# Output product of the experts: the partial third tile of tokens in plain float32 on two column groups

## The chip, the cores and the metric

The kernel runs on one core of one Trainium2 chip. The metric is the device time of one execution in microseconds (us). The core's engines run side by side and meet at semaphores: TensorE (PE in the rows, its weight loads PEld), VectorE (DVE), ScalarE (ACT), GpSimd (POOL), and the queue of SyncE (SP), which issues DMAs.

## What is computed

The program is a chain of stages on 4096 tokens of 256 features. The change touches one of them, a mixture of experts, which runs twice (the reference calls it with the same weights before and after the linear attention):

```
E = 32; K = 2; CF = 1.2; D = 256; F = 1024
C = int(math.ceil(T * K / E * CF))          # T = 4096, so C = 308
...
xe = jnp.zeros((E, C, D), x.dtype).at[flat_e, pos_d].add(x_rep, mode='drop')
he = jax.nn.gelu(jnp.einsum('ecd,edf->ecf', xe, w1) + b1[:, None, :], approximate=False)
ye = jnp.einsum('ecf,efd->ecd', he, w2) + b2[:, None, :]
```

Each of 32 experts takes 308 rows of 256 features, makes 1024 hidden features `he` with GELU, and makes 256 features `ye` from them. With two rounds this is 64 experts. All is float32 at the interface.

## The kernel before

`moe_experts` does one expert after another, with buffers in pairs (p = 0, 1). Its products use a split form: a float32 matrix is cut into a high part (a cast to float32r, `cut_high`) and a low part (the rest, `cut_low`), and `split_matmul` (lines 76 to 82) issues three float32r matmuls for each pair: high by high, high by low, low by high.

**TensorE**, per expert: the first product, 8 blocks f of 128 hidden features, each 2 x 3 matmuls of 308 columns into `pH`; then 6 transposes of the next expert's rows into `pX`; then the output product into `pY`. For this one the tokens are the stationary operand, in three tiles of 128, 128 and 52 tokens, the last padded to 64 with zeros. Each tile takes 8 x 3 matmuls of 256 columns, and they go to two halves of `pY` in turn, so that the third tile has to wait until the sum of the first was taken out of `pY` (`y_ready`, line 601).

**ScalarE** makes `h` by GELU from `pH`, block by block, 308 columns each, into a ring of 4 (line 639), and copies `pX` once an expert.

**VectorE**, in a fixed order per expert: for each of 8 blocks the cast `hTh` and the difference `hTl` of 308 columns (after the first block it also takes the third sum of the expert before, `take_y`, line 691); then it splits `w1s` and `xT` of the next expert; `take_y` of tile 0; the cast `w2h` of the next expert's `w2s`; `take_y` of tile 1.

**GpSimd** makes `w2l`, the low part of w2, as soon as `w2h` is cast, and stores the results. **SyncE** loads x, w1, w2 and b2 of each expert; `w2s` has one buffer, so its load waits for `w2_split`, the end of the work of GpSimd on the expert before (line 558).

Of the kernel before, what the change touches and what calls it, by code (L numbers as in the profile page):

```python
# [9 lines left out]
F32 = mybir.dt.float32  # L10
# [6 lines left out]
P = 128  # L17
# [478 lines left out]
def moe_experts(nc, tag, E, C, F, xe, ye, cst, w1, b1, w2, b2):  # L496
# [9 lines left out]
    HC = math.ceil(C / 32) * 32  # L506
    stationary = [(at_row, math.ceil(n / 32) * 32) for at_row, n in tiles]
    with ExitStack() as memory:
        ph = Phase(nc, memory, tag)

        w1s, w2s = ph.sb("w1s", [P, DK, F]), ph.sb("w2s", [P, FK, D])
        NR = 4
# [4 lines left out]
        hTh, hTl = ([ph.sb(f"hT{n}{p}", [P, FK, HC], F32R) for p in range(2)] for n in "hl")  # L517
# [11 lines left out]
        w1_loaded, w2_loaded = ph.sem("w1_loaded"), ph.sem("w2_loaded")  # L529
        b2_loaded, x_loaded = ph.sems("b2_loaded"), ph.sems("x_loaded")  # L530
# [3 lines left out]
        padded = ph.sem("padded")  # L534
# [5 lines left out]
        def _(sp):  # L540
            for s in (w1_loaded, w2_loaded, *b2_loaded):
                sp.sem_inc(s, 16)
# [3 lines left out]
            with sp.Fori(0, E // 2) as i:  # L546
                for p in range(2):
# [27 lines left out]
        def _(pe):  # L575
# [8 lines left out]
            pe.wait_ge(padded, 4)  # L584

            def expert(i, p, last_of_all=False):
# [13 lines left out]
                for j, (at_row, n) in enumerate(stationary):  # L600
                    pe.wait_ge(y_ready, after(NJ * e + max(j - 2, -1)))
                    rows = slice(at_row, at_row + n)
                    for f in range(FK):
                        if j == 0:
                            pe.wait_ge(h_split, after(FK * e + f))
                        last = split_matmul(nc, pY[0:n, j % 2, 0:D], (hTh[p][:, f, rows], hTl[p][:, f, rows]),
                                            (w2h[p][:, f, :], w2l[p][:, f, :]), f == 0, f == FK - 1)
                    last.then_inc(y_in_psum, 1)

# [9 lines left out]
        def _(act):  # L619
# [31 lines left out]
        def _(dve):  # L651
            for s in (y_ready, high_cut, w1_split, x_split, h_split):
                dve.sem_inc(s, LEAD)
            for p in range(2):
                for part in (hTh[p], hTl[p]):
                    nc.vector.memset(part[:, :, C:HC].bitcast(F32), 0.0).then_inc(padded, 1)

# [15 lines left out]
            def cut_w2(e, p):  # L673
                dve.wait_ge(w2_loaded, landed(e))
                dve.wait_ge(y_in_psum, after(NJ * (e - 1) - 1))
                cut_high(nc.vector, w2h[p][:], w2s[:]).then_inc(high_cut, 1)
# [3 lines left out]
            cut_w2(0, 0)  # L680

            def take_y(i, p, j):

                e = 2 * i + p
                if j == 0:
                    dve.wait_ge(b2_loaded[p], landed(i))
                    if not (isinstance(i, int) and i == 0):
                        dve.wait_ge(stored[p], sw_landed(i - 1, 2))
                dve.wait_ge(y_in_psum, after(NJ * e + j))
                n = tiles[j][1]  # L690
                nc.vector.tensor_tensor(yo[p][0:n, j, :], pY[0:n, j % 2, 0:D], b2s[p][0:n, :],  # L691
                                        ALU.add).then_inc(y_ready, 1)

            def expert(i, p, last_of_all=False):
                e = 2 * i + p
                for f in range(FK):
# [3 lines left out]
                    split(hTh[p][:, f, 0:C], hTl[p][:, f, 0:C], h[:, f % NR, :], CUTS * e + 2 + f, h_split)  # L700
# [6 lines left out]
                if not last_of_all:  # L707
                    cut_w2(e + 1, 1 - p)
# [13 lines left out]
        def _(pool):  # L722
            pool.sem_inc(w2_split, LEAD)

            def low_w2(e, p):
                pool.wait_ge(high_cut, after(CUTS * e + 1))
                cut_low(nc.gpsimd, w2l[p][:], w2s[:], w2h[p][:]).then_inc(w2_split, 1)
# [1637 lines left out]
```

## Time and profile before

| | us |
|---|---|
| median of 3 runs | 3681.19 |
| lowest and highest run | 3672.45, 3684.29 |
| the profiled execution: device time | 3678.22 |
| the profiled execution: span of its trace | 3676.6 |
| mean granted TensorE clock of it | 0.904 of full speed |

The span runs from the first to the last instruction; 1.6 us of the device time lie around it. The two rounds of `moe_experts` take about 158 to 694 us and 1350 to 1888 us of the span. A row of the timeline gives the start and the duration of an instruction, and in brackets how long the engine had stood idle before it and whose work ended that. A "128*64" on a TensorE row is the stationary operand (rows * columns), the next pair the moving one. A plain float32 matmul leaves two records, one matmul of float32r leaves one.

### The profile page before, as it was taken

What the parts mean: (1) busy time and instruction counts of PE and PEld (TensorE: products, weight loads), DVE (VectorE), ACT (ScalarE), POOL (GpSimd) and SP (SyncE); (2) the same over time, 40 slices, a digit from 0 to 9 for tenths busy, and PEclk for the clock granted to TensorE, in tenths of its full rate; (3) what the DMA queues carried; (4) which work ended last, traced back from release to release, by engine and by line L of the source; (5) the groups of instructions that cost most, each with busy time, mean ns of one, the idle gap of its engine ahead of it and who ended that gap; (6) DMA issues with size and microseconds to landing.
All of it is one profiled execution on the core that took longest, in us unless ns stands there. A gap on an engine that the chain in (4) does not pass through costs nothing. (4 is left out here: it accounts for less than half of the span.)

```text
span 3676.6 us, 62797 instructions
## 1 busy us (share of the span) xinstructions
PE 2896.3 (79%) x21631; PEld 2110.9 (57%) x21631; DVE 2649.2 (72%) x4819; ACT 1659.8 (45%) x1678; POOL 1836.4 (50%) x1054
## 2 busy tenths in 40 slices
PE   4499999519999549999974996678778778777499
PEld 4399999506666449999963982123223223223398
DVE  7577777547766657777757656688888888878565
ACT  1133232101111113333322227999998999998032
POOL 4433333450000443333345008999999999998100
PEclk9999999758988569999976998899999989999699
DMA  5445455220000145555543000020321312303300
GB/s 202 138 168 175 167 172 170 88 73 1 1 0 1 48 136 168 175 167 175 167 118 87 3 0 29 1 64 18 70 47 36 70 24 53 75 7 74 90 24 23
DMA packets 241193, 303.67 MB, mean 83 GB/s; under 512 B 99013, under 2 KB 203753, under 8 KB 234985
## 3 DMA queue, kind: packets, MB, share of 16 engines
q1 hardware_dynamic: 214972, 246.06, 22.8%
q0 software_dynamic: 19456, 53.77, 4.3%
q8 instruction: 114, 1.87, 0.2%
q10 hardware_dynamic: 6576, 1.37, 0.2%
q14 instruction: 75, 0.61, 0.1%
HBM read 224.57 MB, written 72.37 MB: 81 GB/s over the span
## 5 line engine op out<-in xcount | busy, mean ns | idle before, releaser
L2136 POOL TENSOR_TENSOR window_pair<-window_feat 128x1056 f32<-128x1056 f32 x512 | 1118.0, 2236 | 46.9 <-PE window_pW L2003 34.6
L2091 ACT ACTIVATE window_pair<-window_pair,tables_offset 128x2048 f32<-128x2048 f32 x512 | 996.6, 1998 | 42.6 <-POOL window_pair L2136 23.8
L2003 PE MATMUL window_pW<-window_pair,tables_reduce 128*32 128x512 f32 x4096 | 567.3, 636 | 194.1 <-ACT window_pair L2091 178.6
L2196 DVE TENSOR_TENSOR window_pair<-window_feat,window_pB 128x992 f32<-128x992 f32 x512 | 600.7, 1182 | 62.2 <-PE window_pW L2003 61.3
L73 POOL TENSOR_TENSOR moe_experts_w2l<-moe_experts_w2s,moe_experts_w2h 128x2048 fp32r<-128x2048 f32 x64 | 295.2, 4613 | 607.9 <-DVE moe_experts_w2h L68 607.9
L80 PE MATMUL moe_experts_pY<-moe_experts_w2h,moe_experts_hTh 128*128 128x256 f32 (+1 forms) x1536 | 441.6, 287 | 24.4 <-DVE moe_experts_yo L691 24.3
L639 ACT ACTIVATE moe_experts_h<-moe_experts_pH,moe_experts_b1T 128x308 f32<-128x308 f32 x512 | 256.8, 518 | 445.4 <-PE moe_experts_pH L82 413.8
L82 PE MATMUL moe_experts_pY<-moe_experts_w2h,moe_experts_hTl 128*128 128x256 f32 (+1 forms) x1536 | 432.1, 281 | 0.0
L81 PE MATMUL moe_experts_pY<-moe_experts_w2l,moe_experts_hTh 128*128 128x256 f32 (+1 forms) x1536 | 431.7, 281 | 0.0
L68 DVE CAST moe_experts_hTh<-moe_experts_h 128x308 fp32r<-128x308 f32 x512 | 199.4, 390 | 243.0 <-ACT moe_experts_h L639 243.0
L2003 PEld LDWEIGHTS window_pW<-window_pair,tables_reduce 128*32 128x32 f32 x4096 | 91.0, 112 | 416.2 <-ACT window_pair L2091 278.3
L80 PE MATMUL moe_experts_pH<-moe_experts_xTh,moe_experts_w1h 128*128 128x308 f32 x1024 | 312.9, 306 | 14.7 <-DVE moe_experts_xTl L73 14.7
L82 PE MATMUL moe_experts_pH<-moe_experts_xTh,moe_experts_w1l 128*128 128x308 f32 x1024 | 312.2, 305 | 0.0
L81 PE MATMUL moe_experts_pH<-moe_experts_xTl,moe_experts_w1h 128*128 128x308 f32 x1024 | 311.9, 305 | 0.0
L80 PEld LDWEIGHTS moe_experts_pY<-moe_experts_w2h,moe_experts_hTh 128*128 128x128 f32 (+1 forms) x1536 | 262.0, 171 | 41.1 <-DVE moe_experts_yo L691 36.9
L81 PEld LDWEIGHTS moe_experts_pY<-moe_experts_w2l,moe_experts_hTh 128*128 128x128 f32 (+1 forms) x1536 | 262.3, 171 | 0.0
L82 PEld LDWEIGHTS moe_experts_pY<-moe_experts_w2h,moe_experts_hTl 128*128 128x128 f32 (+1 forms) x1536 | 262.1, 171 | 0.0
L73 DVE TENSOR_TENSOR moe_experts_hTl<-moe_experts_h,moe_experts_hTh 128x308 fp32r<-128x308 f32 x512 | 245.6, 480 | 17.5
L1549 POOL TENSOR_TENSOR all_x_res<-all_x_res,linear_y 128x256 f32 x32 | 23.3, 729 | 381.9 <-DVE linear_y L1666 381.9
L80 PEld LDWEIGHTS moe_experts_pH<-moe_experts_xTh,moe_experts_w1h 128*128 128x128 f32 x1024 | 194.5, 190 | 15.0 <-issue 15.0
L82 PEld LDWEIGHTS moe_experts_pH<-moe_experts_xTh,moe_experts_w1l 128*128 128x128 f32 x1024 | 194.7, 190 | 0.0
L81 PEld LDWEIGHTS moe_experts_pH<-moe_experts_xTl,moe_experts_w1h 128*128 128x128 f32 x1024 | 194.3, 190 | 0.0
(297 smaller groups left out, 5728.6 us busy)
## 6 DMA issues: line engine op xcount, KB each, us to landing
moe_experts_w1s<-in_L_ffn_w_dram SPq DMA_DIRECT2D x64, 1024.0 KB, 5.0
moe_experts_w2s<-in_L_ffn_w_dram SPq DMA_DIRECT2D x64, 1024.0 KB, 5.4
window_wide<-window_band SPq DMA_DIRECT2D x64, 512.0 KB, 6.2
moe_experts_xr<-xe SPq DMA_DIRECT2D x64, 256.0 KB
ye<-moe_experts_yo POOLq DMA_DIRECT2D x64, 256.0 KB, 5.3
window_band<-window_prob SPq DMA_DIRECT2D x32, 512.0 KB, 4.8
xe<-moe_route_zeros SPq DMA_DIRECT2D x9, 1024.0 KB, 16.3
moe_experts_b2s<-in_L_ffn_b_dram SPq DMA_DIRECT2D x64, 128.0 KB, 5.0
```

The costliest lines, as they stand in the source:

```text
L68: return dve.tensor_copy(high, whole)
L73: return eng.tensor_tensor(low, whole, high.bitcast(F32), ALU.subtract)
L80: nc.tensor.matmul(out, lh, rh, start=first, stop=False)
L81: nc.tensor.matmul(out, lh, rl, start=False, stop=False)
L82: return nc.tensor.matmul(out, ll, rh, start=False, stop=last)
L639: nc.scalar.activation(h[:, f % NR, :], pH[:, f % NH, 0:C], ACT.Gelu, bias=b1T[:, f, at(e)]).then_inc(h_ready, 1)
L1549: nc.gpsimd.tensor_tensor(x_res[:, at(c), :], x_res[:, at(c), :], spread(y[:], 1, 1), ALU.add).then_inc(y_added, 1)
L2003: last = nc.tensor.matmul(pW[q * FT:(q + 1) * FT, b, :], wt["reduce"][:, k].rearrange("p two h k -> p (two h k)"), pair[st % RING][:, q, : ...
L2091: nc.scalar.activation(pair[st % RING][:], pair[st % RING][:], ACT.Gelu, bias=wt["offset"][:, st:st + 1]).then_inc(s["gelu_ready"], 1)
L2136: nc.gpsimd.tensor_tensor(pair[st % RING][:, :, DVE_TOKENS:GW], feat[p][:, :, st + 1 + DVE_TOKENS:st + 1 + GW], feat[p][:, :, W + DVE_TOKE ...
L2196: nc.vector.tensor_tensor(pair[st % RING][:, :, 0:DVE_TOKENS].rearrange("p (b q) t -> p b q t", q=HALF), feat[p][:, :, st + 1:st + 1 + DVE ...
```

## The change

In the third tile the output product no longer uses split operands. TensorE multiplies `h` (float32, as ScalarE wrote it) by `w2s` (float32, as it was loaded) in plain float32. For each f there are two matmuls of 128 columns: features 0 to 127 go to partitions 0 to 51 of `pY`, features 128 to 255 to partitions 64 to 115, so that they use different column groups of the array (columns 0 to 63, and 64 to 127). Since nobody reads the split form of the last 52 tokens, VectorE splits 256 columns of each block of `h` and not 308, and the zero padding goes. VectorE adds b2 to the third tile in two instructions of 52x128. `h` has a ring of 16 blocks (two experts) and `w2s` two buffers; both are free again when the third tile of the expert two before is done (`y_in_psum`), and for `w2s` this takes the place of the wait for `w2_split`.

```diff
-        w1s, w2s = ph.sb("w1s", [P, DK, F]), ph.sb("w2s", [P, FK, D])
-        NR = 4
+        w1s = ph.sb("w1s", [P, DK, F])
+        w2s = [ph.sb(f"w2s{p}", [P, FK, D]) for p in range(2)]
+        NR = 2 * FK
...
-                    sp.wait_ge(w2_split, after(e - 1))
-                    sp.dma_start(w2s[:], w2[at(e), :, :].rearrange("a (k q) d -> q (a k) d", q=P)
-                                 ).then_inc(w2_loaded, 16)
+                    sp.wait_ge(y_in_psum, after(NJ * (e - 2) + NJ - 1))
+                    sp.dma_start(w2s[p][:], w2[at(e), :, :].rearrange("a (k q) d -> q (a k) d", q=P)
+                                 ).then_inc(w2_loaded[p], 16)
...
+                pe.wait_ge(y_ready, after(NJ * e + NJ - 3))
+                for f in range(FK):
+                    for side in range(2):
+                        last = nc.tensor.matmul(pY[side * HALF:side * HALF + REST, whole % 2, 0:P],
+                                                h[:, FK * p + f, FULL:C], w2s[p][:, f, side * P:(side + 1) * P],
+                                                start=(f == 0), stop=(f == FK - 1))
+                last.then_inc(y_in_psum, 1)
...
-                    nc.scalar.activation(h[:, f % NR, :], pH[:, f % NH, 0:C], ACT.Gelu,
+                    if f == 0:
+                        act.wait_ge(y_in_psum, after(NJ * (e - 2) + NJ - 1))
+                    nc.scalar.activation(h[:, FK * p + f, :], pH[:, f % NH, 0:C], ACT.Gelu,
...
-            for p in range(2):
-                for part in (hTh[p], hTl[p]):
-                    nc.vector.memset(part[:, :, C:HC].bitcast(F32), 0.0).then_inc(padded, 1)
...
+                for side in range(2):
+                    cols = slice(side * P, (side + 1) * P)
+                    last = nc.vector.tensor_tensor(yo[p][0:REST, j, cols], pY[side * HALF:side * HALF + REST, j % 2, 0:P],
+                                                   b2s[p][0:REST, cols], ALU.add)
+                last.then_inc(y_ready, 1)
...
-                    split(hTh[p][:, f, 0:C], hTl[p][:, f, 0:C], h[:, f % NR, :], CUTS * e + 2 + f, h_split)
+                    split(hTh[p][:, f, :], hTl[p][:, f, :], h[:, FK * p + f, 0:FULL], CUTS * e + 2 + f, h_split)
```

On TensorE, at the end of an expert's output product, 24 instructions stood for the third tile; the first six of them and the wait at the first:

```order
L80 MATMUL moe_experts_pY<-moe_experts_w2h,moe_experts_hTh 64x256 [waits moe0_experts_y_ready]
L81 MATMUL moe_experts_pY<-moe_experts_w2l,moe_experts_hTh 64x256
L82 MATMUL moe_experts_pY<-moe_experts_w2h,moe_experts_hTl 64x256
L80 MATMUL moe_experts_pY<-moe_experts_w2h,moe_experts_hTh 64x256
L81 MATMUL moe_experts_pY<-moe_experts_w2l,moe_experts_hTh 64x256
L82 MATMUL moe_experts_pY<-moe_experts_w2h,moe_experts_hTl 64x256
```

Now all of the tile is 16 plain matmuls, in front of the next expert's first product as before; the wait for `y_ready` stands at the first of them again:

```order
L613 MATMUL moe_experts_pY<-moe_experts_w2s,moe_experts_h 52x128 [waits moe0_experts_y_ready]
L613 MATMUL moe_experts_pY<-moe_experts_w2s,moe_experts_h 52x128 x15
L80 MATMUL moe_experts_pH<-moe_experts_xTh,moe_experts_w1h 128x308 [waits moe0_experts_h_ready,moe0_experts_x_split,moe0_experts_w1_split]
L81 MATMUL moe_experts_pH<-moe_experts_xTl,moe_experts_w1h 128x308
L82 MATMUL moe_experts_pH<-moe_experts_xTh,moe_experts_w1l 128x308
L80 MATMUL moe_experts_pH<-moe_experts_xTh,moe_experts_w1h 128x308
```

On VectorE, from the first to the second block of an expert's `h` (`yo` is what `take_y` writes), before:

```order
L68 CAST moe_experts_hTh<-moe_experts_h 128x308
L73 TENSOR_TENSOR moe_experts_hTl<-moe_experts_h,moe_experts_hTh 128x308
L691 TENSOR_TENSOR moe_experts_yo<-moe_experts_pY,moe_experts_b2s 52x256
L68 CAST moe_experts_hTh<-moe_experts_h 128x308
L73 TENSOR_TENSOR moe_experts_hTl<-moe_experts_h,moe_experts_hTh 128x308
```

and now:

```order
L68 CAST moe_experts_hTh<-moe_experts_h 128x256
L73 TENSOR_TENSOR moe_experts_hTl<-moe_experts_h,moe_experts_hTh 128x256
L701 TENSOR_TENSOR moe_experts_yo<-moe_experts_pY,moe_experts_b2s 52x128 x2
L68 CAST moe_experts_hTh<-moe_experts_h 128x256
L73 TENSOR_TENSOR moe_experts_hTl<-moe_experts_h,moe_experts_hTh 128x256
```

Eight pairs of casts and differences an expert get narrower, and the one taking of the third tile has become two.

## Rows read from the trace of the kernel before

**Rows 1.** Timeline, VectorE: start us, duration us, instruction, idle before.
```profile
409.73 1.35 DVE L68 CAST moe_experts_hTh<-moe_experts_h 128x308 fp32r<-128x308 f32 x1 [3.21 <-ACT moe_experts_h L639]
411.51 0.41 DVE L691 TENSOR_TENSOR moe_experts_yo<-moe_experts_pY,moe_experts_b2s 52x256 f32<-52x256 f32 x1
411.85 0.30 DVE L68 CAST moe_experts_hTh<-moe_experts_h 128x308 fp32r<-128x308 f32 x1
...
416.66 0.48 DVE L73 TENSOR_TENSOR moe_experts_hTl<-moe_experts_h,moe_experts_hTh 128x308 fp32r<-128x308 f32 x1
417.05 1.22 DVE L68 CAST moe_experts_w1h<-moe_experts_w1s 128x2048 fp32r<-128x2048 f32 x1
418.31 2.29 DVE L73 TENSOR_TENSOR moe_experts_w1l<-moe_experts_w1s,moe_experts_w1h 128x2048 fp32r<-128x2048 f32 x1
...
421.23 0.41 DVE L691 TENSOR_TENSOR moe_experts_yo<-moe_experts_pY,moe_experts_b2s 128x256 f32<-128x256 f32 x1
421.56 1.22 DVE L68 CAST moe_experts_w2h<-moe_experts_w2s 128x2048 fp32r<-128x2048 f32 x1
```
**Rows 2.** Timeline, GpSimd.
```profile
406.28 4.63 POOL L73 TENSOR_TENSOR moe_experts_w2l<-moe_experts_w2s,moe_experts_w2h 128x2048 fp32r<-128x2048 f32 x1 [8.98 <-DVE moe_experts_w2h L68]
...
422.86 4.60 POOL L73 TENSOR_TENSOR moe_experts_w2l<-moe_experts_w2s,moe_experts_w2h 128x2048 fp32r<-128x2048 f32 x1 [8.98 <-DVE moe_experts_w2h L68]
```
**Rows 3.** Timeline, TensorE: third tile's start, next expert's start, next third tile.
```profile
405.11 0.33 PE L80 MATMUL moe_experts_pY<-moe_experts_w2h,moe_experts_hTh 128*64 128x256 f32 x1 [0.58 <-DVE moe_experts_yo L691]
...
407.97 0.30 PE L80 MATMUL moe_experts_pH<-moe_experts_xTh,moe_experts_w1h 128*128 128x308 f32 x1
...
421.16 0.28 PE L82 MATMUL moe_experts_pY<-moe_experts_w2h,moe_experts_hTl 128*128 128x256 f32 x1
421.70 0.33 PE L80 MATMUL moe_experts_pY<-moe_experts_w2h,moe_experts_hTh 128*64 128x256 f32 x1 [0.26 <-DVE moe_experts_yo L691]
```
**Rows 4.** Timeline, VectorE: the next expert's first cast.
```profile
427.70 0.32 DVE L68 CAST moe_experts_hTh<-moe_experts_h 128x308 fp32r<-128x308 f32 x1 [4.59 <-ACT moe_experts_h L639]
```
**Rows 5.** Groups by line and shape, ScalarE, all of the span: count, busy, mean ns, idle before.
```profile
L639 ACT ACT_TABLE_LOAD x30 | 38.5, 1283 | 282.5 <-PE moe_experts_pH L82 282.5
```
**Rows 6.** Timeline, weight loads of window attention's reduction (128x512 columns, four column groups).
```profile
2402.53 0.13 PEld L2003 LDWEIGHTS window_pW<-window_pair,tables_reduce 128*32 128x32 f32 x4 [0.30 <-issue]
2402.96 0.13 PEld L2003 LDWEIGHTS window_pW<-window_pair,tables_reduce 128*32 128x32 f32 x4 [0.30 <-issue]
```
**Rows 7.** Timeline, TensorE in the linear attention: whole-array and four-group float32 in turn.
```profile
1003.47 0.49 PE L1437 MATMUL linear_pC<-linear_qk,linear_state 128*128 128x128 f32 x2
1003.89 0.42 PE L1440 MATMUL linear_pC<-linear_scores,linear_v 128*32 128x128 f32 x8
1004.25 0.49 PE L1437 MATMUL linear_pC<-linear_qk,linear_state 128*128 128x128 f32 x2
```
**Rows 8.** Groups by line and shape, all of the span: weight loads, mean ns.
```profile
L81 PEld LDWEIGHTS moe_experts_pY<-moe_experts_w2l,moe_experts_hTh 128*128 128x128 f32 x1024 | 193.2, 189 | 0.0
...
L81 PEld LDWEIGHTS moe_experts_pY<-moe_experts_w2l,moe_experts_hTh 128*64 128x64 f32 x512 | 69.1, 135 | 0.0
```
**Rows 9.** Waits of the SP queue, 200 to 600 us: total us, times, longest.
```profile
SPq L559 <- POOL moe_experts_w2l L73: 150.4, 24, 6.3
```
**Rows 10.** The page's DMA issues: KB each, median us from issue to landing.
```profile
moe_experts_w2s<-in_L_ffn_w_dram SPq DMA_DIRECT2D x64, 1024.0 KB, 5.4
```
**Rows 11.** Busy us (instructions) of PE, PEld, DVE, ACT, POOL; granted clock, DMA share, GB/s.
```profile
200.00:600.00 400.00, 390.27 (x3008) 379.85 (x3007) 299.02 (x548) 127.35 (x228) 141.34 (x72) 1.00 0.51 170
...
915.70:919.16 3.46, 2.15 (x19) 1.55 (x17) 3.39 (x12) 0.00 (x0) 0.72 (x1) 1.00 0.01 2
919.16:929.40 10.24, 10.24 (x58) 6.21 (x57) 3.83 (x9) 0.98 (x2) 0.00 (x0) 0.50 0.01 2
...
2403.93:2412.00 8.07, 5.01 (x44) 1.90 (x44) 8.07 (x9) 7.57 (x6) 8.07 (x5) 1.00 0.12 34
```
**Rows 12.** Timeline, TensorE in the linear attention, just ahead of a fall of the clock.
```profile
918.05 1.13 PE L1419 MATMUL linear_pS<-linear_q_of,linear_qk 32*128 32x256 f32 x8 [1.31 <-DVE linear_q_of L1596]
```

More of the change, by code:

```diff
@@ L505, in moe_experts @@
     whole = C // P
-    HC = math.ceil(C / 32) * 32
-    stationary = [(at_row, math.ceil(n / 32) * 32) for at_row, n in tiles]
+    FULL = whole * P
+    REST = C - FULL
+    HALF = P // 2
+    assert NJ == whole + 1 and REST <= HALF
     with ExitStack() as memory:
         ph = Phase(nc, memory, tag)
-        w1s, w2s = ph.sb("w1s", [P, DK, F]), ph.sb("w2s", [P, FK, D])
-        NR = 4
+        w1s = ph.sb("w1s", [P, DK, F])
+        w2s = [ph.sb(f"w2s{p}", [P, FK, D]) for p in range(2)]
+        NR = 2 * FK
         h = ph.sb("h", [P, NR, C])
@@ L516, in moe_experts @@
         xTh, xTl = ([ph.sb(f"xT{n}{p}", [P, DK, C], F32R) for p in range(2)] for n in "hl")
-        hTh, hTl = ([ph.sb(f"hT{n}{p}", [P, FK, HC], F32R) for p in range(2)] for n in "hl")
+        hTh, hTl = ([ph.sb(f"hT{n}{p}", [P, FK, FULL], F32R) for p in range(2)] for n in "hl")
         CUTS = FK + 2
@@ L540, in _ @@
         def _(sp):
-            for s in (w1_loaded, w2_loaded, *b2_loaded):
+            for s in (w1_loaded, *w2_loaded, *b2_loaded):
                 sp.sem_inc(s, 16)
@@ L599, in expert @@
                 pe.wait_ge(w2_split, after(e))
-                for j, (at_row, n) in enumerate(stationary):
+                for j in range(whole):
                     pe.wait_ge(y_ready, after(NJ * e + max(j - 2, -1)))
-                    rows = slice(at_row, at_row + n)
+                    rows = slice(j * P, (j + 1) * P)
                     for f in range(FK):
@@ L671, in split_x, with cut_w2 @@
                 cut_low(nc.vector, xTl[p][:], pX[:, :, 0:C], xTh[p][:]).then_inc(x_split, 1)
-            def cut_w2(e, p):
-                dve.wait_ge(w2_loaded, landed(e))
+            def cut_w2(e, i, p):
+                dve.wait_ge(w2_loaded[p], landed(i))
                 dve.wait_ge(y_in_psum, after(NJ * (e - 1) - 1))
-                cut_high(nc.vector, w2h[p][:], w2s[:]).then_inc(high_cut, 1)
+                cut_high(nc.vector, w2h[p][:], w2s[p][:]).then_inc(high_cut, 1)
             split_w1(0, 0)
             split_x(0, 0)
-            cut_w2(0, 0)
+            cut_w2(0, 0, 0)
             def take_y(i, p, j):
@@ L689, in take_y @@
                 dve.wait_ge(y_in_psum, after(NJ * e + j))
[L690 to L692 removed]
+                if j < whole:
+                    nc.vector.tensor_tensor(yo[p][:, j, :], pY[:, j % 2, 0:D], b2s[p][:], ALU.add).then_inc(y_ready, 1)
+                    return
+                for side in range(2):
[3 more added lines that the diff above has]
+                last.then_inc(y_ready, 1)
             def expert(i, p, last_of_all=False):
@@ L726, in low_w2 @@
                 pool.wait_ge(high_cut, after(CUTS * e + 1))
-                cut_low(nc.gpsimd, w2l[p][:], w2s[:], w2h[p][:]).then_inc(w2_split, 1)
+                cut_low(nc.gpsimd, w2l[p][:], w2s[p][:], w2h[p][:]).then_inc(w2_split, 1)
             def store(e, p):
```

10 lines of the change are left out of this document (4 added, 6 removed).

## Prediction

> **What bounds the kernel now.** I read the busy shares of a stretch first, then the waits, then the timelines of three engines over one expert. In 200 to 600 us, the middle of the first round, TensorE is busy 390 of 400 us, VectorE 299, GpSimd 141, at a granted clock of 1.00 [rows 11]. That looks like a TensorE bound, and a cheaper third tile would then give all it saves. The timeline says otherwise. From one third tile to the next, TensorE stands still once, in front of the third tile, waiting for VectorE to take the first sum: 0.58 and 0.26 us of idle time [rows 3]. Its own work runs from the expert's first matmul at 407.97 to the last of tile 1 at 421.16, 13.31 us with that one's 0.12, and the third tile takes 405.11 to 407.97, 2.86 us for 24 matmuls, 0.119 each: 16.17 us [rows 3]. The period is 422.86 - 406.28 = 16.58 us [rows 2].
>
> The ring that closes at 16.58 is VectorE and GpSimd in turn. GpSimd makes `w2l` for 4.63 us, to 410.91 [rows 2]. VectorE's first cast of `h` lies at 409.73, lasts 1.35 us where the next one takes 0.30, and ends at 411.08, 0.17 us after GpSimd [rows 1]: it doesn't get on while GpSimd runs. From there VectorE has no idle time: eight blocks of `h`, w1, x, the first sum at 421.23, `w2h` from 421.56 to 422.78 [rows 1], and with `w2h` GpSimd starts at 422.86 [rows 2]. 11.78 + 4.60 + 0.17 = 16.55, the period.
>
> Every second expert has something on top: ScalarE loads a table of 1.283 us, 30 times in the two rounds [rows 5]. Behind one, the first cast comes at 427.70 and waits for ScalarE [rows 4], 428.02 at its end, while GpSimd ended at 427.46, so without it the cast would have ended at 427.63 [rows 2]: 0.39 us, and this part does hang on TensorE, whose first block the table load waits for [rows 5].
>
> **The change, part by part.** *Third tile on TensorE.* Out go 24 matmuls, 2.86 us. In come 16 plain float32 matmuls, two records each, 32 records of 128 columns. Their price is not in the trace in this form; the nearest row is the reduction of window attention, four column groups of 32, with 512 columns. Its bursts of four records come 2402.96 - 2402.53 = 0.43 us apart [rows 6]. At the rate of 0.119 us for 256 columns [rows 3] four records one after the other would be 4 x 2 x 0.119 = 0.95 us even at one pass each, so the groups do run at once, and a record of a plain matmul costs 0.43 x 128/512 = 0.107 us for 128 columns. With two groups at once the tile is 16 x 0.107 = 1.72 us. Changing between whole-array and column-group matmuls costs something: in the linear attention two whole-array records and two bursts of 128 columns each fill 1003.47 to 1004.25, 0.78 us, where 4 x 0.107 = 0.43 would do [rows 7]. So 0.35 us for one change each way; some of the way in is hidden, since TensorE waits there for VectorE anyway. I take 0.25 (bounds 0 and 0.35). Tile: 1.97 us, 0.89 less; TensorE's own period 15.28.
>
> *h on VectorE.* 52 columns fewer in eight casts and eight differences. A cast takes 1.22 us for 2048 columns and 0.30 for 308, 0.53 ns a column; a difference 2.29 and 0.48, 1.04 ns [rows 1]: 0.028 and 0.054 us less each. The first cast waits for GpSimd, so seven count: 7 x 0.028 + 8 x 0.054 = 0.63 us. *Taking the third tile* is now two instructions of 128 columns. One of 256 holds VectorE from 411.51 to 411.85, 0.34 us [rows 1]; with 128 columns less, 0.34 - 0.13 = 0.21, so two cost 0.42, 0.08 more (bounds: 0.00 if they cost no more, 0.34 if both cost as much as the whole one; nothing makes two faster than one). Net on the ring: 0.55 us (0.29 to 0.63).
>
> *Loads.* The load of `w2s` waits for GpSimd 150.4 us in 24 experts, 6.3 each [rows 9]; that wait goes, and it follows the load of w1 at once. Worth nothing: `w2s` lands 5.4 us after its issue [rows 10] and is cast much later. Does it harm w1? w1's next load can go when its split ends at 418.31 + 2.29 = 420.60; its cast comes a period after 417.05, at 433.63 [rows 1], 13 us later, and both in line take 2 x 5.4 = 10.8. Hidden. If that cover were gone, the ring would wait for what is missing. *Rings.* `h` with 16 blocks frees ScalarE from VectorE's pace; ScalarE isn't on the ring. The new waits on the third tile of two experts before are met long ago. *Padding.* Four small memsets a round go, while the first weights load: nothing.
>
> *Does something new become late?* Tile 0's last block of h: tile 1 ends at 421.28, 16 blocks of 3 x 0.119 lie before it, so tile 0 starts at 415.57 and needs block 7 at 418.07; its split ends at 416.66 + 0.48 = 417.14 [rows 1]. 0.93 us in hand; TensorE moves up 0.89, VectorE 0.55, so 0.59 is left. The new period is the ring's, 16.58 - 0.55 = 16.03, and TensorE (15.28) then waits 0.75 us more an expert in front of the third tile.
>
> *Sum*, against the profiled execution's 3678.2 us (span 3676.6): 2 x 31 passages from expert to expert x 0.55 = 34.1. Behind 28 table loads (30, less the first expert of each round) 28 x 0.39 = 10.9, since `h` is there 0.89 us sooner and GpSimd then decides. In each round's last expert no GpSimd work follows, so TensorE sets the end: 2 x (0.89 + 0.89 - 0.08) = 3.4. Together 48 us. The profiled execution lies 3 us below the median of 3681.2; from the median, 3633 us.
>
> *The page and the row.* The rows say that VectorE with GpSimd, not TensorE, sets the pace [rows 1 to 3]. The Trainium skill, "TensorEngine Tiling (Array Packing)", PSUM Bottleneck, says that packing speeds up TensorE but not the emptying of PSUM, which may become the limit. By that rule alone, with one more instruction to empty and nothing else, the change would lose 62 x 0.08 = 5 us; it leaves out the narrower split, which is where I find the gain. If TensorE were the limit, the sum would be 62 x 0.89 + 3 = 58 us.
>
> *The second page.* In the reduction the next burst's weight loads stand at 2402.53 beside running matmuls, and bursts keep to 0.43 us [rows 6]: the loads are hidden. The Trainium skill, "TensorE: Matmul & The Clock Gate", Part 3, has weight loads overlap with running matmuls only where the row group differs, and both sides here use all rows. A load takes 189 ns for 128 columns and 135 for 64, 0.84 ns a column, 0.044 us for 52 [rows 8]; by the rule the tile would be 16 x 0.151 + 0.25 = 2.67 us. Even that is under 2.72, so the ring would still hold.
>
> **The rivals.** TensorE takes over from the ring when the tile costs over 16.03 - 13.31 = 2.72 us.
>
> *A: the groups don't run at once.* With records in pairs for each side, strict order could leave them one behind the other: 32 x 0.107 + 0.25 = 3.67 us. Period 16.98 against a mean of (16.58 + 16.58 + 0.39)/2 = 16.77 now: 62 x 0.21 = 13, and 2 x 2 x 0.81 = 3 at the ends: slower, 3697 us. For it: no row has two groups of 64, and here each group has its own moving operand. Against: four groups overlap in full in rows 6. If weight loads were bare as well, 32 x 0.151 + 0.25 = 5.08 us, 3790 us.
>
> *B: the clock falls.* TensorE will stand idle some 1.3 us at a stretch before the third tile, then run a tile on 104 of 128 columns. In the linear attention it stood idle 1.31 us [rows 12], in a stretch with 2.15 of 3.46 us busy, and then the granted clock was 0.50 (1.2 GHz) for 10.24 us [rows 11]. Against: around 2404 to 2412 in window attention TensorE was busy 5.01 of 8.07 us and kept 1.00 (2.4 GHz) [rows 11]. One such fall costs 5.1 us of TensorE's work, less 3 x 0.75 of slack if it comes once in three experts: 2.9 us, or 60 us in 62 passages, 48 - 60: slower, 3693 us. It decides from one fall in about four experts; rarer falls eat only part of the gain. The Trainium skill, "TensorE: Matmul & The Clock Gate", HAM oscillation, has the clock fall where TensorE idles between bursts; the rows show both outcomes.
>
> *C: VectorE gains less.* If the two takings cost 0.34 each, the net is 0.29: 62 x 0.29 + 10.9 + 2.9 = 32, 3649 us. *D: TensorE's whole saving arrives*, because VectorE's order has slack that I don't see: 58 us, 3623 us.
>
> **How the numbers follow.** A measurement of this kernel tells about 0.3%, 11 us, from no change. Forecast, 3633: 0.62. C and what lies between: 0.12. D: 0.08. A: 0.07, all slower. B: 0.11, of which 0.05 slower, 0.03 within 0.3%, 0.03 still faster. Faster 0.62 + 0.12 + 0.08 + 0.03 = 0.85, less 0.01 for a trifle in C: 0.84; same 0.04; slower 0.12. The range takes in C and D with 7 us for the scatter of the runs shown: 3616 to 3656.
>
> **What would show it.** In the profile after: period of GpSimd's `w2l` 16.0 us, alike for both kinds of expert; the first cast always ending about 0.17 us behind GpSimd; TensorE's idle time before the third tile 1.0 to 1.4 us, named VectorE; third tile about 2.0 us in 32 records; differences of 0.43 us; clock 1.00 in 200 to 600 us. A period that follows TensorE, a third tile over 2.7 us, or a clock under 1.00 there would make the forecast wrong, as would VectorE idle time between blocks of `h`.

## The result, and the profile after

| | before | after |
|---|---|---|
| median, us | 3676.98 (3672.45 to 3684.29, 4 runs) | 3635.84 (3634.14 to 3640.28, 4 runs) |
| profiled execution, device time | 3678.22 | 3640.28 |
| span of its trace | 3676.6 | 3638.7 |
| mean granted clock | 0.904 | 0.904 |

The ratio is 0.9888, 95% interval 0.9869 to 0.9908: 41 us faster, where 48 were forecast; the two profiled executions differ by 38. The before column takes in one run more than the table ahead of the prediction, and its median lies 4 us lower. Here are the rows that answer to those read before.

Busy time by engine, profile after, the two stretches in the middle of the rounds (columns as in rows 11); it answers to [rows 11]:

```profile
200.00:600.00 400.00, 382.14 (x3313) 367.00 (x3312) 313.84 (x588) 130.13 (x233) 145.65 (x73) 1.00 0.53 177
1400.00:1800.00 400.00, 382.68 (x3301) 367.48 (x3299) 315.37 (x597) 131.99 (x237) 143.44 (x75) 1.00 0.53 175
```

TensorE is now less busy (382 for 390 us) though more experts fit into the stretch, at the same clock of 1.00. Timeline of GpSimd, after, answering to [rows 2]:

```profile
399.54 4.60 POOL L73 TENSOR_TENSOR moe_experts_w2l<-moe_experts_w2s,moe_experts_w2h 128x2048 fp32r<-128x2048 f32 x1 [8.55 <-DVE moe_experts_w2h L68]
415.74 4.59 POOL L73 TENSOR_TENSOR moe_experts_w2l<-moe_experts_w2s,moe_experts_w2h 128x2048 fp32r<-128x2048 f32 x1 [8.53 <-DVE moe_experts_w2h L68]
431.93 4.60 POOL L73 TENSOR_TENSOR moe_experts_w2l<-moe_experts_w2s,moe_experts_w2h 128x2048 fp32r<-128x2048 f32 x1 [8.54 <-DVE moe_experts_w2h L68]
```

The period is 16.20 us, from here to the next expert and from that to the one after it: both kinds are alike, where they were 16.58 and 16.94. Timeline of VectorE, after, behind a table load of ScalarE; it answers to [rows 1] and [rows 4]:

```profile
419.82 0.66 DVE L68 CAST moe_experts_hTh<-moe_experts_h 128x256 fp32r<-128x256 f32 x1 [3.83 <-ACT moe_experts_h L649]
420.52 0.42 DVE L73 TENSOR_TENSOR moe_experts_hTl<-moe_experts_h,moe_experts_hTh 128x256 fp32r<-128x256 f32 x1
420.86 0.58 DVE L701 TENSOR_TENSOR moe_experts_yo<-moe_experts_pY,moe_experts_b2s 52x128 f32<-52x128 f32 x2
421.37 0.28 DVE L68 CAST moe_experts_hTh<-moe_experts_h 128x256 fp32r<-128x256 f32 x1
421.68 0.43 DVE L73 TENSOR_TENSOR moe_experts_hTl<-moe_experts_h,moe_experts_hTh 128x256 fp32r<-128x256 f32 x1
...
427.26 2.29 DVE L73 TENSOR_TENSOR moe_experts_w1l<-moe_experts_w1s,moe_experts_w1h 128x2048 fp32r<-128x2048 f32 x1
429.58 0.80 DVE L73 TENSOR_TENSOR moe_experts_xTl<-moe_experts_pX,moe_experts_xTh 128x616 fp32r<-128x616 f32 x1
```

GpSimd's `w2l` ended at 420.33, the first cast at 420.48, 0.15 us behind, even with the table load ahead. The two takings hold VectorE from 420.86 to 421.37, 0.51 us, and `xTl` starts 2.32 us behind `w1l`. Timeline of TensorE and the SP queue, after, answering to [rows 3]:

```profile
413.53 0.38 SPq L558 DMA_DIRECT2D moe_experts_w1s<-in_L_ffn_w_dram  x1
413.57 0.28 PE L82 MATMUL moe_experts_pY<-moe_experts_w2h,moe_experts_hTl 128*128 128x256 f32 x1
414.58 1.96 PE L613 MATMUL moe_experts_pY<-moe_experts_w2s,moe_experts_h 128*52 128x128 f32 x32 [0.73 <-DVE moe_experts_yo L697]
416.46 0.41 PE L80 MATMUL moe_experts_pH<-moe_experts_xTh,moe_experts_w1h 128*128 128x308 f32 x1
416.58 0.37 SPq L561 DMA_DIRECT2D moe_experts_w2s<-in_L_ffn_w_dram  x1
416.71 0.30 PE L81 MATMUL moe_experts_pH<-moe_experts_xTl,moe_experts_w1h 128*128 128x308 f32 x1
```

The tile takes 1.88 us from start to start of the next work, in 32 records. Waits, after, 200 to 600 us (total us, times, longest):

```profile
PE moe_experts_pY L613 <- DVE moe_experts_yo L697: 17.9, 25, 0.8
```

TensorE stands idle 0.72 us (17.9 / 25) in front of every third tile, where it was 0.26 and 0.58. The tile got cheaper, and a good part of what it saved goes into this longer wait.

### The profile page after: what moved, and what is told of

Read it like the earlier page. It is cut to its first block and busy times, and to the rows that moved or that the text cites. A ratio compares the mean times of both kernels' runs of the same rounds, so it can differ in the third digit from the quotient of the medians.

```text
span 3638.7 us, 64029 instructions
## 1 busy us (share of the span) xinstructions
PE 2839.9 (78%) x22143; PEld 2041.8 (56%) x22143; DVE 2657.7 (73%) x4875; ACT 1660.1 (46%) x1678; POOL 1835.3 (50%) x1054
## 3 DMA queue, kind: packets, MB, share of 16 engines
q8 instruction: 115, 1.88, 0.2%
## 5 line engine op out<-in xcount | busy, mean ns | idle before, releaser
L68 DVE CAST moe_experts_hTh<-moe_experts_h 128x256 fp32r<-128x256 f32 x512 | 222.0, 434 | 195.7 <-ACT moe_experts_h L649 195.7
L80 PE MATMUL moe_experts_pY<-moe_experts_w2h,moe_experts_hTh 128*128 128x256 f32 x1024 | 295.0, 288 | 0.1
L81 PE MATMUL moe_experts_pY<-moe_experts_w2l,moe_experts_hTh 128*128 128x256 f32 x1024 | 288.0, 281 | 0.0
L82 PE MATMUL moe_experts_pY<-moe_experts_w2h,moe_experts_hTl 128*128 128x256 f32 x1024 | 287.9, 281 | 0.0
L73 DVE TENSOR_TENSOR moe_experts_hTl<-moe_experts_h,moe_experts_hTh 128x256 fp32r<-128x256 f32 x512 | 217.9, 426 | 17.6
L80 PEld LDWEIGHTS moe_experts_pY<-moe_experts_w2h,moe_experts_hTh 128*128 128x128 f32 x1024 | 192.6, 188 | 4.3 <-DVE moe_experts_hTl L73 0.5
L81 PEld LDWEIGHTS moe_experts_pY<-moe_experts_w2l,moe_experts_hTh 128*128 128x128 f32 x1024 | 192.8, 188 | 0.0
L82 PEld LDWEIGHTS moe_experts_pY<-moe_experts_w2h,moe_experts_hTl 128*128 128x128 f32 x1024 | 192.7, 188 | 0.0
```

The costliest lines, as they stand in the source:

```text
L68: return dve.tensor_copy(high, whole)
L73: return eng.tensor_tensor(low, whole, high.bitcast(F32), ALU.subtract)
L80: nc.tensor.matmul(out, lh, rh, start=first, stop=False)
L81: nc.tensor.matmul(out, lh, rl, start=False, stop=False)
L82: return nc.tensor.matmul(out, ll, rh, start=False, stop=last)
```

## The experiments

All times are medians in us, with the ratio to the kernel before on the same chip and its 95% interval. "Period" is the mean distance of one expert's cast of `w1h` to the next over 27 passages in each round, 14 of the plain kind and 13 behind a table load; before it is 16.753 (16.58 and 16.94 in turn), after 16.205. Stages that no edit touches also differ between profiled executions: the stretch between the two rounds took 641.6 us before, 644.8 after, and 630.5 (e8) to 648.7 (e14) over all runs. So a difference of a few us between two medians says little, and the periods decide.

**Buffers alone: e2.** The kernel before with `w2s` in two buffers, its new wait, and a longer ring of `h`.

```diff
-        NR = 4
+        w2s = [ph.sb(f"w2s{p}", [P, FK, D]) for p in range(2)]
+        NR = FK
...
-                    sp.wait_ge(w2_split, after(e - 1))
+                    sp.wait_ge(y_in_psum, after(NJ * (e - 2) + NJ - 1))
```

> The kernel before with the buffers and loads of the change alone: w2s in two buffers, its load no longer behind GpSimd, h in a ring of 8 blocks. Both theories: no change, 3677 us within 4, period of GpSimd's w2l alternating 16.58 and 16.95 us. If the earlier load of w2 is worth something, up to 20 us faster, and the first cast or the w2h cast would come sooner.

Measured: 3677.97, ratio 0.9991 (0.9975 to 1.0007), periods 16.56 and 16.94, within 0.02 of before. Loads and rings are worth nothing here that these runs can tell.

**Narrower split alone: e8.**

```diff
-                    split(hTh[p][:, f, 0:C], hTl[p][:, f, 0:C], h[:, f % NR, :], ...
+                    split(hTh[p][:, f, 0:whole * P], hTl[p][:, f, 0:whole * P], h[:, f % NR, 0:whole * P], ...
```

> The kernel before with the narrower split alone: VectorE casts and splits 256 columns; the third tile runs its 24 split matmuls as before, on zeros (this part of the result is left out). Ring theory: the ring falls to 16.58 - 0.63 = 15.95 us, TensorE's own 16.17 takes over, for all 62 passages against a mean of 16.77: 37 us faster, about 3640 us, with hardly any idle time before the third tile. TensorE theory: 3677 us, since nothing is taken from TensorE.

Measured: 3637.81, ratio 0.9883 (0.9855 to 0.9911), as fast as the whole change, with the 24 matmuls of TensorE's third tile as they were. Timeline of GpSimd, e8:

```profile
397.79 4.62 POOL L73 TENSOR_TENSOR moe_experts_w2l<-moe_experts_w2s,moe_experts_w2h 128x2048 fp32r<-128x2048 f32 x1 [8.42 <-DVE moe_experts_w2h L68]
413.72 4.60 POOL L73 TENSOR_TENSOR moe_experts_w2l<-moe_experts_w2s,moe_experts_w2h 128x2048 fp32r<-128x2048 f32 x1 [8.40 <-DVE moe_experts_w2h L68]
430.19 4.62 POOL L73 TENSOR_TENSOR moe_experts_w2l<-moe_experts_w2s,moe_experts_w2h 128x2048 fp32r<-128x2048 f32 x1 [8.42 <-DVE moe_experts_w2h L68]
```

Busy time by engine, 200 to 600 us, e8:

```profile
200.00:600.00 400.00, 400.00 (x3113) 392.85 (x3112) 293.27 (x568) 131.10 (x234) 147.17 (x75) 1.00 0.53 176
```

A plain passage takes 15.93 us, 0.65 less than 16.58: the forecast's 0.63. The one behind a table load takes 16.47, since TensorE's first block comes late there. The mean of the two is 16.20, and TensorE is busy in all of the 400 us: its own 16.17 us now set the pace, as expected. So this edit makes the ring shorter than it is in the changed kernel, and the bound moves to TensorE; that e8 and the changed kernel are equally fast is a coincidence of two limits, TensorE's at 16.20 and, in the changed kernel, the ring's at 16.20. And e8 leaves a part of the result out: the narrower split can only be had if the third tile does without the split operands, which is what the new tile is for.

**Two takings alone: e9.** The kernel before, the third sum taken in two halves of 128 columns, both from partitions 0 to 51.

```diff
...
+                for side in range(2):
+                    cols = slice(side * P, (side + 1) * P)
+                    last = nc.vector.tensor_tensor(yo[p][0:n, j, cols], pY[0:n, j % 2, cols], b2s[p][0:n, cols],
+                                                   ALU.add)
...
```

> The kernel before, but VectorE takes the third tile in two instructions of 128 columns. In the changed kernel two takings hold VectorE 0.50 us where one held it 0.34, and the split of x starts 0.11 us later behind the split of w1. If only the taking costs: ring 16.58 + 0.16 = 16.74 us, the table passages likewise, 10 us slower than before, 3688 us. If the 0.11 us belong to it too: 17 us slower, 3695 us. TensorE theory: no change.

Measured: 3679.99, ratio 1.0004 (0.9994 to 1.0014), period 16.82 (16.64 and 17.01). Timeline of VectorE, e9:

```profile
414.60 0.47 DVE L697 TENSOR_TENSOR moe_experts_yo<-moe_experts_pY,moe_experts_b2s 52x128 f32<-52x128 f32 x2
415.00 0.30 DVE L68 CAST moe_experts_hTh<-moe_experts_h 128x308 fp32r<-128x308 f32 x1
...
421.46 2.29 DVE L73 TENSOR_TENSOR moe_experts_w1l<-moe_experts_w1s,moe_experts_w1h 128x2048 fp32r<-128x2048 f32 x1
423.67 0.79 DVE L73 TENSOR_TENSOR moe_experts_xTl<-moe_experts_pX,moe_experts_xTh 128x616 fp32r<-128x616 f32 x1
```

Two cost 0.40 us, 0.06 more than one: near the forecast's 0.08, and not the 0.17 that the changed kernel shows. `xTl` stands 2.21 us behind `w1l`, as before. So both expectations of a slower kernel (3688, 3695) were too high; the time alone doesn't tell e9 from no change, and it is the rows and the period that show the 0.06. Something else in the change costs VectorE the rest.

**The second taking from partition 64: e13.** The edit, against e9:

```diff
-                    ... pY[0:n, j % 2, cols], ...
+                    ... pY[side * 64:side * 64 + n, j % 2, 0:P], ...
```

> Kernel before, with the taking of the third tile in two instructions of 52x128, as in e9, but the second reads partitions 64 to 115 of pY, as the change does, where e9 read both from partitions 0 to 51. What it reads there are old values, so the second half of the last 52 rows of each expert is left out of the result. It tells apart what makes VectorE lose 0.17 us more than forecast in the changed kernel. In e9 the two takings hold VectorE 0.40 us and the start of xTl lies 2.21 us behind that of w1l; in the changed kernel 0.50 and 2.32. Theory P, the source partitions 64 to 115 cost it: 0.50 us for the two, mean period 16.82 + 0.10 = 16.92 us, 3680 + 6 = 3686 us; if the 0.11 us at xTl comes from there too, 17.03 us and 3693 us. Theory G, the tile on column groups in TensorE costs it: 0.40 us and 2.21 us as in e9, 3680 us.

Measured: 3698.48, ratio 1.0062 (1.0046 to 1.0078), period 17.05 (16.87 and 17.24). Timeline of VectorE, e13:

```profile
416.30 0.58 DVE L697 TENSOR_TENSOR moe_experts_yo<-moe_experts_pY,moe_experts_b2s 52x128 f32<-52x128 f32 x2
416.80 0.31 DVE L68 CAST moe_experts_hTh<-moe_experts_h 128x308 fp32r<-128x308 f32 x1
...
423.26 2.29 DVE L73 TENSOR_TENSOR moe_experts_w1l<-moe_experts_w1s,moe_experts_w1h 128x2048 fp32r<-128x2048 f32 x1
425.59 0.80 DVE L73 TENSOR_TENSOR moe_experts_xTl<-moe_experts_pX,moe_experts_xTh 128x616 fp32r<-128x616 f32 x1
```

Both numbers of theory P are there: 0.50 us for the two, and 2.33 us from `w1l` to `xTl`. TensorE's third tile is still the old one here, so its column groups have no part in it. By the periods the new source costs 17.05 - 16.82 = 0.23 us an expert. The median rose by more (by the ratios 0.0058, 21 us, against 62 x 0.23 = 14), with runs that spread over 15 us; the profiled spans differ by 3688.2 - 3676.5 = 11.7. What about the source costs it isn't separated: against e9 the second taking reads other partitions (64 to 115), reads other columns (0 to 127 and not 128 to 255), and its source no longer lies on the partitions that it writes (0 to 51). "Reading partitions 64 to 115" stands below for all three. Why `xTl`, which the edit doesn't touch and which comes almost nine us later, starts 0.11 us late is open.

**The new tile with the wide split: e1.** The changed kernel, but VectorE splits all 308 columns (and `h` has 8 blocks to make room).

```diff
-                    split(hTh[p][:, f, :], hTl[p][:, f, :], h[:, FK * p + f, 0:FULL], CUTS * e + 2 + f, h_split)
+                    split(hTh[p][:, f, :], hTl[p][:, f, :], h[:, f, :], CUTS * e + 2 + f, h_split)
...
```

> The changed kernel, but VectorE casts and splits all 308 columns of each block of h again (h in a ring of 8 blocks, to make room); the last 52 columns of the split form are read by nobody. Ring theory (VectorE and GpSimd in turn set the period, and the narrower split is the gain): the ring gets 7 x 0.028 + 8 x 0.054 = 0.63 us longer, 16.20 + 0.63 = 16.83 us, against a mean of 16.77 before: about 3677 us, the whole gain gone, TensorE waiting 1.4 us and more before the third tile. TensorE theory (what the cheaper third tile saves on TensorE is what arrived): TensorE's work is as in the changed kernel, so 3636 us.

Measured: 3682.27, ratio 1.0005 (0.9989 to 1.0021), period 16.84, all alike. Timeline of TensorE, e1:

```profile
406.58 1.96 PE L613 MATMUL moe_experts_pY<-moe_experts_w2s,moe_experts_h 128*52 128x128 f32 x32 [1.17 <-DVE moe_experts_yo L697]
```

The cheap tile without the narrower split gives nothing on balance, and TensorE waits 1.17 us in front of it. The balance has two sides: the passages behind a table load are no longer longer than the others, which is worth half of 0.36 us a passage, and every passage bears the three costs on VectorE found above, 16.58 + 0.06 + 0.10 + 0.11 = 16.85, against 16.76 for the mean of both kinds before.

**Without table loads: e14.** The kernel before, ScalarE's loop written out.

```diff
-            with act.Fori(0, E // 2 - 1) as i:
+            for i in range(E // 2 - 1):
```

> Kernel before, ScalarE's loop over pairs of experts written out in full, so that the table load at each turn of the loop goes; nothing else is changed. It measures the term of 28 x 0.39 = 10.9 us of the prediction by itself. Theory, every second period is longer (16.94 against 16.58 us) only because the first h comes behind a table load: all periods are 16.58 us and the time is 3678 - 28 x 0.36 = 3668 us. Rival, the longer period belongs to the loop's turn in another way (branches, the loads): the periods keep alternating, 3678 us.

Measured: 3666.63, ratio 0.9968 (0.9956 to 0.9979). Timeline of GpSimd, e14:

```profile
403.83 4.63 POOL L73 TENSOR_TENSOR moe_experts_w2l<-moe_experts_w2s,moe_experts_w2h 128x2048 fp32r<-128x2048 f32 x1 [8.99 <-DVE moe_experts_w2h L68]
420.40 4.60 POOL L73 TENSOR_TENSOR moe_experts_w2l<-moe_experts_w2s,moe_experts_w2h 128x2048 fp32r<-128x2048 f32 x1 [8.97 <-DVE moe_experts_w2h L68]
436.96 4.62 POOL L73 TENSOR_TENSOR moe_experts_w2l<-moe_experts_w2s,moe_experts_w2h 128x2048 fp32r<-128x2048 f32 x1 [8.98 <-DVE moe_experts_w2h L68]
```

All periods are 16.56 to 16.58: the longer kind was the table load's, worth 10 us by itself (3676.29 for the kernel before on this chip, less 3666.63). The rival, 3678 with periods in turn, is out.

**A tile half as long again: e4.** The first four blocks are multiplied twice, 48 records.

```diff
-                for f in range(FK):
+                for n, f in enumerate((*range(FK // 2), *range(FK))):
...
-                                                start=(f == 0), stop=(f == FK - 1))
+                                                start=(f == 0), stop=(n == FK // 2 - 1 or f == FK - 1 and n > FK // 2))
```

> The changed kernel with half of the third tile's matmuls done once more ahead of it (f 0 to 3, then all; the sum starts anew, so the result is the same): 8 more pairs of records x 0.109 = 0.87 us more on TensorE an expert, tile 2.86 us. Ring theory: TensorE's own period becomes 13.36 + 2.86 = 16.22 us, just at the ring's 16.20, so the wait before the third tile eats it: 3636 to 3641 us. TensorE theory: 62 x 0.87 + 2 = 56 us slower, 3692 us.

Measured: 3661.17, ratio 0.9947 (0.9928 to 0.9965), periods 16.17 and 16.77 in turn. Neither the ring alone nor TensorE alone gives this. Timeline of TensorE and ScalarE, e4:

```profile
402.00 2.83 PE L613 MATMUL moe_experts_pY<-moe_experts_w2s,moe_experts_h 128*52 128x128 f32 x48 [0.29 <-DVE moe_experts_yo L697]
...
422.40 1.28 ACT L649 ACT_TABLE_LOAD   x1 [9.15 <-PE moe_experts_pH L82]
```

The third tile shown waits 0.29 us; the next one, at 418.26 and ahead of the table load, doesn't wait at all (13 such waits, 3.7 us in total, from 200 to 600 us, for 25 in the changed kernel). With the tile as measured in e12 below, TensorE's own period is here 15.40 + 8 x 0.109 = 16.27 us, just over the ring's 16.20. That is worth 62 x 0.07 = 4 us. The rest comes with the passages behind a table load, where the path goes TensorE's first block, table load, first cast, as in the kernel before. My expectation took the threshold from the plain passage only. All passages together lose 62 x (16.457 - 16.205) = 16 us; the medians lie 25 apart, 22 by the ratios, and the rest of that isn't in the passages.

**Plain float32 without groups: e10,** eight matmuls of 256 columns and one taking; **and the sides in turn: e3,** the two loops exchanged, so that eight matmuls go to one column group and then eight to the other.

```diff
-                    for side in range(2):
-                        last = nc.tensor.matmul(pY[side * HALF:side * HALF + REST, whole % 2, 0:P], ...
+                    last = nc.tensor.matmul(pY[0:REST, whole % 2, 0:D], h[:, FK * p + f, FULL:C], w2s[p][:, f, :],
...
-                for side in range(2):
...
+                nc.vector.tensor_tensor(yo[p][0:REST, j, :], pY[0:REST, j % 2, 0:D], b2s[p][0:REST, :],
...
```

and e3:

```diff
-                for f in range(FK):
-                    for side in range(2):
+                for side in range(2):
+                    for f in range(FK):
```

> The changed kernel without column groups: the third tile as 8 plain float32 matmuls of 256 columns on partitions 0 to 51, and taken by VectorE in one instruction. 16 records x 2 x 0.107 = 3.43 us. Ring theory: the ring is 0.17 us shorter than in the changed kernel, but TensorE's own period, 13.31 + 3.43 = 16.74 us (about 17.1 behind a table load), takes over: 45 us slower than the changed kernel, about 3680 us. If the tile's length didn't matter at all: 3626 us.

> The changed kernel with the two loops of the third tile exchanged: all eight f of one side, then all of the other, so that neighbours in the order use the same column group. If the groups overlap only where neighbours differ, the tile is 32 x 0.107 + 0.25 = 3.67 us, TensorE's own period 17.0 us and, behind a table load, some 17.6: 62 passages x (17.3 - 16.2) = 68 us slower than the changed kernel, about 3705 us. If the order makes no difference (TensorE finds the other group's work by itself, or the two never overlapped): 3636 us.

Measured: e10 3705.69, ratio 1.0078 (1.0059 to 1.0096), period 17.13 (16.66 and 17.64); e3 3685.62, ratio 1.0022 (1.0012 to 1.0031), period 16.93 (16.42 and 17.47). Timeline of TensorE, first e10:

```profile
410.77 3.66 PE L612 MATMUL moe_experts_pY<-moe_experts_w2s,moe_experts_h 128*52 128x256 f32 x16
414.35 0.41 PE L80 MATMUL moe_experts_pH<-moe_experts_xTh,moe_experts_w1h 128*128 128x308 f32 x1
```

and e3:

```profile
408.12 3.31 PE L613 MATMUL moe_experts_pY<-moe_experts_w2s,moe_experts_h 128*52 128x128 f32 x32 [0.29 <-DVE moe_experts_yo L697]
411.36 0.41 PE L80 MATMUL moe_experts_pH<-moe_experts_xTh,moe_experts_w1h 128*128 128x308 f32 x1
```

Plain float32 as such is slower than the old tile: 3.58 us from start to start against 2.86. One side after the other takes 3.24 us for what takes 1.88 in pairs: the trace has the records of one side 0.109 us apart, and only a few around the change of side closer. All of the gain on TensorE comes from the two groups, and nearly only where neighbouring matmuls go to different ones. Both kernels are slower than before, and TensorE is busy 400 (e10) and 397 (e3) of 400 us. e10 lost more than expected (3706 for 3680), since its tile is longer than 3.43 us and the change of operand type, below, had no price; e3 lost less (3686 for 3705), since its tile was shorter than the 3.67 us expected. So the version of the change that is right without column groups would have been a loss.

**TensorE made the bound: e7 and e6.** `w2l` is made by VectorE right behind `w2h`, in the kernel before (e7) and in the changed one (e6), which cuts GpSimd out of the ring.

```diff
-                cut_high(nc.vector, w2h[p][:], w2s[p][:]).then_inc(high_cut, 1)
+                split(w2h[p][:], w2l[p][:], w2s[p][:], CUTS * e + 1, w2_split)
...
-            def low_w2(e, p):
-                pool.wait_ge(high_cut, after(CUTS * e + 1))
-                cut_low(nc.gpsimd, w2l[p][:], w2s[p][:], w2h[p][:]).then_inc(w2_split, 1)
```

> The kernel before with the same one edit: VectorE makes w2l. Ring theory: TensorE's own 16.17 us decides, and behind a table load the chain through TensorE and ScalarE stays at 16.94: mean 16.56 against 16.76, 12 us faster, 3665 us. Together with the run of the same edit on the changed kernel it gives what the change is worth when TensorE sets the pace: 3665 - 3596 = 69 us, against 41 as measured. TensorE theory: the distance of the two stays 41 us.

> The changed kernel with GpSimd taken out of the ring: VectorE makes w2l itself, right behind w2h (2.29 us on VectorE for 4.60 us on GpSimd, during which VectorE's cast stood still). Ring theory: the ring falls to 16.2 - 4.6 - 0.2 + 2.2 = 13.6 us, TensorE's own 13.36 + 1.99 = 15.35 decides, behind a table load 15.75: 62 x (16.2 - 15.55) = 40 us faster than the changed kernel, 3596 us. TensorE theory (it is paced by TensorE already): 3636 us, or slower since VectorE has more to do.

Measured: e7 3664.87, ratio 0.9969 (0.9957 to 0.9982), periods 15.83 and 17.23; e6 3597.40, ratio 0.9779 (0.9762 to 0.9796), periods 15.08 and 16.11. The same change that is worth 41 us on the ring is worth 3664.87 - 3597.40 = 67 where TensorE sets the pace (70 by the ratios, since the two ran on different chips). Read from the 62 passages alone it is 33 us there and 56 here. The pair also shows that it was GpSimd that held the first cast. Timeline of VectorE, e7:

```profile
405.95 0.32 DVE L68 CAST moe_experts_hTh<-moe_experts_h 128x308 fp32r<-128x308 f32 x1 [0.87 <-ACT moe_experts_h L639]
```

It takes 0.32 us where it took 1.35 with GpSimd at work [rows 1], and so do all 62 of e7, 0.32 to 0.33. Those of e6 and e12 (256 columns) take 0.29 to 0.30, where the changed kernel's take 0.66 to 2.34.

**And without table loads: e12,** e6 with the edit of e14.

> The changed kernel with w2l on VectorE and ScalarE's loop over the experts written out, so that its table load at the head of each turn (1.28 us, every second expert) goes. If the table load still delays those passages as worked out (15.75 us against 15.35), it gives 62 x 0.2 = 12 us more: 3584 us. If they are hidden by then: as the same kernel with the loop, 3596 us.

Measured: 3592.29, ratio 0.9772 (0.9754 to 0.9790), period 15.41. Busy time by engine, 200 to 600 us, e12:

```profile
200.00:600.00 400.00, 400.00 (x3480) 385.84 (x3479) 371.31 (x650) 125.69 (x234) 32.80 (x52) 1.00 0.57 186
```

TensorE has no idle time left. This is the fastest kernel of the study, 44 us under the changed one. Against e6 the medians differ by only 5 us, where 12 were expected, and their intervals overlap; the period, 15.58 to 15.41, shows that the table load did still cost something.

## Why the prediction was right, and where it was off

**The bound: right.** The ring of VectorE and GpSimd set the pace and still does. e1 and e8 show it from both sides: the new tile without VectorE's part gives nothing on balance, and VectorE's part without the new tile gives as much as the whole, until TensorE's own work stops it.

**The number: right, and in part by luck.** 3633 us was forecast and 3636 came. But the saving was forecast as 48 us and was 41 by the medians, 38 by the profiled executions. It came out closer because the 48 were taken off a median of three runs that lay 4 us above that of four.

**The narrower split: right.** 0.63 us forecast, 0.65 in e8.

**The takings: the step that failed.** "Two cost 0.42, 0.08 more" stood with a bound of 0.34. They hold 0.50 to 0.51, 0.17 more: 0.06 for being two (e9), 0.10 for reading partitions 64 to 115 (e13). And 0.11 us more came at `xTl`, which no term had, from the same reading (e13). The net on the ring is then 0.65 - 0.17 - 0.11 = 0.37, and 16.58 - 0.37 = 16.21 against 16.20 in the profile. The forecast was 0.55 and 16.03. This is 62 x 0.18 = 11 us, and the profiled executions lie 48 - 38 = 10 us off the sum.

**The table term: right.** Both kinds are 16.20; of the mean period's fall of 0.548, 0.37 is the ring and 0.18 the table load, 62 x 0.18 = 11 us against 10.9. The rounds' ends: from the last expert's cast of `w1h` to the last instruction of the round it is 25.2 us before and 23.9 after, in both rounds, 2.6 us together against 3.4. With 33 us in the 62 passages that leaves 2 of the 38 us, which lie elsewhere. e14 measures the term by itself, 10 us. e4 shows on what it hangs: on a tile short enough.

**The tile: mis-sized by 0.12 us.** 1.97 us forecast, of which 16 rounds at 0.107 and 0.25 for changing over. The rows of e12, where TensorE never waits, read it undisturbed. Timeline of TensorE, e12:

```profile
403.76 0.28 PE L82 MATMUL moe_experts_pY<-moe_experts_w2h,moe_experts_hTl 128*128 128x256 f32 x1
403.97 1.96 PE L613 MATMUL moe_experts_pY<-moe_experts_w2s,moe_experts_h 128*52 128x128 f32 x32
405.86 0.41 PE L80 MATMUL moe_experts_pH<-moe_experts_xTh,moe_experts_w1h 128*128 128x308 f32 x1
406.11 0.30 PE L81 MATMUL moe_experts_pH<-moe_experts_xTl,moe_experts_w1h 128*128 128x308 f32 x1
```

From the last matmul of tile 1 to the second of the next expert it is 406.11 - 403.76 = 2.35 us. Without the tile it would be 0.12 and 0.14, the usual distances of these two forms, so the tile costs 2.09. The rounds of two records come 0.109 us apart, 1.74 in all, and changing over costs the other 0.35, which was the upper bound. TensorE's own period is then 13.31 + 2.09 = 15.40 us, not 15.28, and e12's is 15.41. Off the path this costs nothing.

**TensorE's wait: too high, by an error of working.** 1.0 to 1.4 us were forecast, 0.72 on average came. The text had TensorE wait "0.75 us more" and added that to the 0.26 and 0.58 of [rows 3]. But 0.75 is 16.03 - 15.28, the ring's period less TensorE's own, and so all of the wait and no addition. With the measured terms it is 16.20 - 15.40 = 0.80 by starts; the row shows 0.73, since it counts from a matmul's modelled end.

**Loads: right in time, wrong in the telling.** The load of `w2s` doesn't follow that of w1 at once: 413.53 and 416.58 us, behind the third tile, for whose reading of `w2s` it now waits. e2 finds nothing for the whole edit.

**The rivals.** A: in pairs the groups run at once; e3 is what A would have looked like, with 3686 us (A said 3697, with a dearer tile). B: the clock stayed 1.00 in both stretches. D: there is no slack in VectorE's order; from 200 to 600 us all its 25 waits stand in front of the first cast. C: it priced the takings at 0.34 each, 0.34 more than before; they and what they do to `xTl` cost 0.28 more. 3636 us lies between forecast and C.

**Weight loads, and emptying PSUM.** Groups by line and shape, weight loads, after:

```profile
L613 PEld LDWEIGHTS moe_experts_pY<-moe_experts_w2s,moe_experts_h 128*52 128x52 f32 x2048 | 109.2, 127 | 55.5 <-DVE moe_experts_yo L697 55.0
```

A load of the new tile takes 127 ns, and yet two records with two loads come every 0.109 us: the loads are hidden. By the line of the Trainium skill, "TensorE: Matmul & The Clock Gate", Part 3, that loads overlap only where the row group differs, the forecast's estimate was 2.67 us; 2.09 came, and the measurement decides against that line for this form. The rows before spoke against it already, with whole-array loads of 189 ns and matmuls every 0.119 us [rows 3, rows 8]. The same Part also lets a load run ahead into a background weight buffer, which would fit these rows; no run tests it. That emptying PSUM may become the limit ("TensorEngine Tiling (Array Packing)", PSUM Bottleneck, in the Trainium skill) agrees in kind with e1 and e13: the engine that empties it was the limit already, and taking two packed halves costs it 0.28 us an expert.

## What to carry to other kernels

Packing a small tile onto column groups pays in full only if TensorE sets the pace: price the taking of the halves on the engine that empties PSUM first, and include where in PSUM they lie, since that cost more here than the second instruction did. The gain of this change came mostly from work that the new tile made needless on another engine. Where an engine's saving ends in a wait, the next gain lies in the ring that it waits for; moving one 4.6 us instruction off GpSimd to VectorE, 2.3 us there, was worth more in the changed kernel than in the one before (38 us against 10, by the medians). A term that hangs on a second kind of passage (here a table load every other expert) has a threshold of its own.

## What was unexpected of the hardware

- Two takings of 52x128 out of PSUM hold VectorE 0.40 us from partitions 0 to 51, and 0.50 if the second reads partitions 64 to 115 and writes partitions 0 to 51. An instruction almost nine us later on the same engine starts 0.11 us later as well, in every kernel here that reads so (the changed one, e1, e3, e4, e6, e12, e13) and in none that doesn't (before, e2, e7 to e10, e14). Its cause was not found.
- Going from float32r matmuls to plain float32 and back costs TensorE 0.35 us: 0.09 on the way in, 0.20 at the return, the rest in the rounds. It is there without column groups (e10: 0.09 us on the way in where TensorE doesn't wait and, over the usual distances, 0.09 and 0.11 at the return), so it doesn't come from the groups. Nor does a narrow stationary tile cost it by itself: in e8 the old tile, float32r with 64 columns, starts 0.12 us behind tile 1 and the next product goes on 0.15 us apart, the usual distances within 0.01. That leaves the type of the operands, or 52 columns in place of 64; no run tests either alone.
- The same 32 records take 1.88 us up to the next product with the groups in turn matmul by matmul, and 3.24 us in e3, with eight matmuls to one group first. Plain float32 of 256 columns takes 3.58 us for 16 records, 0.22 each, where a float32r matmul of the same columns takes 0.119.
